# Cross-attention of a decoder layer in 64-row halves, with the keys stored twice and the probabilities as the stationary operand

### What is the reference?

```python
def xattn(x, mem, mask, rms_scale, q_w, kv_w, out_w):     # B,T,S = 32,112,375; 4 heads of 64, one KV head
    xn, mn = rmsnorm(x, rms_scale), rmsnorm(mem, rms_scale)
    q = einsum('BTD,NDH->BTNH', xn, q_w)
    k, v = einsum('BSD,cKDH->cBSKH', mn, kv_w)
    q, k = rope(q, arange(S, T + S)) * 64 ** -0.5, rope(k, arange(S))
    logits = einsum('BTKGH,BSKH->BKGTS', q, k)
    probs = softmax(where(mask, logits, -2.38e38))
    return einsum('BTNH,NHD->BTD', einsum('BKGTS,BSKH->BTKGH', probs, v), out_w)

x = x + attn(layernorm(x), Wq, Wk, Wv)                    # self-attention, 16 heads of 16
x = x + xattn(layernorm(x), ctx, mask, ...)
x = x + ffn(layernorm(x), ...)                            # 8 experts, each token goes to one
```

### What does the change do?

Keys are stored twice, on partitions 0 to 63 and 64 to 127, queries as two heads above each other. The f32 cross scores of a context tile become two products of 64 rows by 224 columns, one in each half of the array. In the bf16 pass for the maximum the mask is added by a second product of 64 rows; in the f32 pass the mask is the per-partition bias of the exponential, brought onto partitions by three products of one column each. The probabilities become the stationary operand of the values product, twelve products of 65 columns each, whose results lie with tokens on partitions, so that the copy and the four transposes behind it go. The queries take two transposes, not four. In TensorE's order the third context tile moves behind the context projection, and the values product moves from ahead of the transposes of the normed tokens (`x2_turn`) to behind them.

```diff
             def q_turn(b):
                 pe.wait_ge(Z["dve_rope"], b + 1)
-                for g in range(G):
-                    mm = turn(qxT_ps[:, g * T:(g + 1) * T], qrot[:, g * GD:(g + 1) * GD], T, GD)
+                for c in range(GP):
+                    mm = turn(qxT_ps[:, c * T:(c + 1) * T], qrot[:, c * P:(c + 1) * P], T, P)
...
+                pe.wait_ge(Z["act_mask"], b + 1)
                 for t in range(KT):
-                    mm = turn(kxT_ps[:, KP * t:KP * t + KP], krot[:, t, :], KP, GD)
+                    mm = turn(kxT_ps[:, KP * t:KP * t + KP], krot[:, t, :, :].rearrange("p a d -> p (a d)"), KP, P)
+                for t in range(KT):
+                    mm = pe.matmul(kxT_ps[:, S + t:S + t + 1], mask_add[:, KP * t:KP * t + P], first_row[:, 0:1],
+                                   start=True, stop=True)
...
             def cross_max(b, u, S_on):
...
                 for n in range(2):
-                    g = 2 * u + n
-                    mm = pe.matmul(U[u][0:T, n, 0:S], top(qxT[:, g * T:(g + 1) * T]), top(kxT[:, :]),
-                                   start=True, stop=True)
+                    rows = slice(GD * n, GD * n + GD)
+                    pe.matmul(U[u][0:T, n, 0:S], top(qxT[rows, u * T:(u + 1) * T]), top(kxT[rows, 0:S]),
+                              start=True, stop=False)
+                for n in range(2):
+                    rows = slice(GD * n, GD * n + GD)
+                    mm = pe.matmul(U[u][0:T, n, 0:S], ones[rows, 0:T], mask_add[rows, 0:S], start=False, stop=True)
...
+            def xs_region(t, n):
+
+                return U[t % 2][0:KP, n, GW * (t // 2):GW * (t // 2) + GW]
+
+            def cross_scores(t):
+                for n in range(2):
+                    rows = slice(GD * n, GD * n + GD)
+                    pe.matmul(xs_region(t, n), kxT[rows, KP * t:KP * t + KP], qxT[rows, :], start=True, stop=False)
+
+            def cross_shift(t):
+                for n in range(2):
+                    mm = pe.matmul(xs_region(t, n), ones[0:T, 0:KP], neg_diagx[:, GW * n:GW * n + GW],
+                                   start=False, stop=True)
+                mm.then_inc(Z["pe_xexp"], 1)
+
             def cross_exp(b):
+                pe.wait_ge(Z["dve_xmax"], 2 * (b + 1))
+                cross_scores(0)
+                cross_scores(1)
                 pe.wait_ge(Z["pool_Dx"], b + 1)
-                for t in range(KT):
-                    dst = U[t // 2][0:KP, t % 2, 0:G * T]
-                    pe.matmul(dst, kxT[:, KP * t:KP * t + KP], qxT[:, :], start=True, stop=False)
-                    mm = pe.matmul(dst, ones[0:T, 0:KP], neg_diagx, start=False, stop=True)
-                    mm.then_inc(Z["pe_xexp"], 1)
+                cross_shift(0)
+                cross_shift(1)
+
+            def cross_exp_last(b):
+                pe.wait_ge(Z["act_xexp"], KT * b + 1)
+                cross_scores(2)
+                cross_shift(2)
...
                 pe.wait_ge(Z["act_xexp"], KT * (b + 1))
                 pe.wait_ge(Z["dve_x1"], b + 2 if C_on else b + 1)
-                for t in range(KT):
-                    mm = pe.matmul(pvxT_ps, vx[:, t, :], probx[:, t, :], start=(t == 0), stop=(t == KT - 1))
+                for g in range(G):
+                    at = GW * (g % 2) + T * (g // 2)
+                    for t in range(KT):
+                        mm = pe.matmul(pvx_ps[:, g, :], probx[:, t, at:at + T], vx[:, t, :],
+                                       start=(t == 0), stop=(t == KT - 1))
                 mm.then_inc(Z["pe_xpv"], 1)
-
-            def pvx_turn(b):
-                pe.wait_ge(Z["act_pvx"], b + 1)
-                for g in range(G):
-                    mm = turn(pvx_ps[:, g, :], pvxT[:, g * T:(g + 1) * T], R, T)
-                mm.then_inc(Z["pe_pvx"], 1)
...
                 if C_on:
                     kv(C)
                 if L_on:
+                    cross_exp_last(L)
+                if C_on:
+                    x2_turn(C)
+                if L_on:
                     cross_pv(L, C_on)
-                if C_on:
-                    x2_turn(C)
                 if S_on:
                     self_max(S, 0)
                 if C_on:
                     q_proj(C)
                 if S_on:
                     self_max(S, 1)
-                if L_on:
-                    pvx_turn(L)
                 if C_on:
                     k_turn(C)
...
                     act.activation(probx[:, t, :].rearrange("p (n w) -> p n w", n=2),
                                    U[t % 2][0:KP, :, GW * (t // 2):GW * (t // 2) + GW], ACT.Exp,
                                    bias=kxT[0:KP, S + t:S + t + 1], scale=GD ** -0.5).then_inc(Z["act_xexp"], 1)
...
+            def mask_op(b):
                 act.wait_ge(Z["ld_mask"], 16 * (b + 1))
+                act.wait_ge(Z["pe_xmax"], 2 * b)
+                act.wait_ge(Z["pe_kT"], b)
+                act.activation(mask_add[:, 0:S], mask_rows[:, :], ACT.Copy, bias=-BIG, scale=BIG)\
                    .then_inc(Z["act_mask"], 1)
```

More of the change, by code:

```diff
@@ L39 @@
 R = GD + 1
+GP = G // 2
+GW = GP * T
 def constants():
@@ L152, in decoder @@
         pvT = carve(P, [VG, T])
-        kxT = carve(R, [S])
-        qxT = carve(R, [G * T])
+        kxT = carve(P, [S + KT])
+        qxT = carve(P, [GP * T])
         vx = carve(KP, [KT, R])
-        mask_row = carve(R, [S], U8)
+        mask_rows = carve(P, [S], U8)
+        mask_add = carve(P, [S + KT], BF16)
+        first_row = carve(P, [2], BF16)
         nm = carve(T, [H])
@@ L170, in decoder @@
         krb = carve(KP, [KT, GD])
-        krot = carve(KP, [KT, GD])
+        krot = carve(KP, [KT, 2, GD])
         enc = carve(T, [D])
         encT = carve(P, [KC, T])
-        pvxT = carve(R, [G * T])
         redT = carve(HD, [T])
@@ L238, in decoder @@
         q_ps = b4[0:T, 0:D]
-        qxT_ps = b4[0:GD, 0:G * T]
-        pvxT_ps = b5[0:R, 0:G * T]
+        qxT_ps = b4[:, 0:GW]
         pvx_ps = b5[0:T, 0:G * R].rearrange("p (g r) -> p g r", g=G)
@@ L248, in decoder @@
         kv_ps = b7[0:KP, 0:KT * 2 * GD].rearrange("p (k n) -> p k n", k=KT)
-        kxT_ps = b7[0:GD, 0:S]
+        kxT_ps = b7[:, 0:S + KT]
         x3T_ps = b7[:, 0:KC * T].rearrange("p (k t) -> p k t", k=KC)
@@ L269, in decoder @@
                  "pe_xT", "pe_x2T", "pe_qk", "pe_v", "pe_q", "pe_smax", "pe_qT", "pe_xmax", "pe_sexp", "pe_x3T",
-                 "pe_xexp", "pe_red", "pe_pv", "pe_logit", "pe_xpv", "pe_pvT", "pe_pvx", "pe_kv", "pe_encT", "pe_kT", "pe_out",
+                 "pe_xexp", "pe_red", "pe_pv", "pe_logit", "pe_xpv", "pe_pvT", "pe_kv", "pe_encT", "pe_kT", "pe_out",
                  "act_xT", "act_x2T", "act_kT", "act_v", "act_qT", "act_sexp", "act_x3T", "act_xexp", "act_red",
-                 "act_sq", "act_kxT", "act_pvT", "act_pvx", "act_encT",
+                 "act_sq", "act_kxT", "act_pvT", "act_encT",
                  "dve_qexp", "dve_rope", "dve_x3", "dve_smax", "dve_xmax", "dve_x1", "dve_bn2", "dve_bn1", "dve_bn3",
@@ L310, in context @@
                 sp.wait_ge(Z["act_mask"], b)
+                sp.wait_ge(Z["ones_ready"], 1)
                 plain(sp)
-                sp.dma_start(mask_row[GD:R, :], a["mask"][b]).then_inc(Z["ld_mask"], 16)
+                sp.dma_start(mask_rows[0:GD + 1:GD, :], a["mask"][b].to_broadcast([2, S])).then_inc(Z["ld_mask"], 16)
             def context_rows(b):
@@ L597, in iteration @@
                 if L_on:
-                    cross_pv(L, C_on)
+                    cross_exp_last(L)
                 if C_on:
                     x2_turn(C)
+                if L_on:
+                    cross_pv(L, C_on)
                 if S_on:
@@ L772, in q_copy @@
                 act.wait_ge(Z["pe_xexp"], KT * b)
-                copy(qxT[0:GD, :], qxT_ps).then_inc(Z["act_qT"], 1)
+                copy(qxT[:, :], qxT_ps).then_inc(Z["act_qT"], 1)
             def self_exp(b, c):
@@ L787, in cross_exp @@
                 act.wait_ge(Z["pe_xpv"], b)
+                act.wait_ge(Z["act_kxT"], b + 1)
                 for t in range(KT):
                     act.wait_ge(Z["pe_xexp"], KT * b + t + 1)
-                    act.activation(probx[:, t, :], U[t // 2][0:KP, t % 2, 0:G * T], ACT.Exp,
-                                   scale=GD ** -0.5).then_inc(Z["act_xexp"], 1)
+                    act.activation(probx[:, t, :].rearrange("p (n w) -> p n w", n=2),
+                                   U[t % 2][0:KP, :, GW * (t // 2):GW * (t // 2) + GW], ACT.Exp,
+                                   bias=kxT[0:KP, S + t:S + t + 1], scale=GD ** -0.5).then_inc(Z["act_xexp"], 1)
             def red_copy(b):
@@ L796, in red_copy @@
                 copy(redT[:], redT_ps).then_inc(Z["act_red"], 1)
[L798 to L801, removed]
             def enc_copy(b):
@@ L810, in k_copy @@
                 act.wait_ge(Z["pe_xexp"], KT * b)
-                copy(kxT[0:GD, :], kxT_ps).then_inc(Z["act_kxT"], 1)
+                act.wait_ge(Z["act_xexp"], KT * b)
```

(23 more changed lines are left out.)

### What did one profiled run look like?

How to read it: one execution, slowest core, us unless ns; L and a number is a source line. 1 busy time by engine, 2 the same in 40 slices (tenths; PEclk the granted TensorE clock), 3 DMA queues, 4 the chain that set the end, 5 groups by cost and what they waited for, 6 DMA issues and landing times.

```text
span 1004.7 us, 23423 instructions
## 1 busy us (share of the span) xinstructions
PE 926.3 (92%) x6586; PEld 678.4 (68%) x6587; DVE 508.1 (51%) x1587; ACT 500.7 (50%) x1412; POOL 281.3 (28%) x466
## 2 busy tenths in 40 slices
PE   4799999999999999999999999986199999999994
PEld 2566666666666666666666666653189999999993
DVE  3567677666777677767767677743211111111110
ACT  1445655555555655565555655541145455544551
POOL 2223333333333333333333333221102121221211
PEclk9999999999999999999999999976589999999998
DMA  4222232223222232222121112530301112111110
GB/s 139 77 57 82 68 100 79 81 65 87 84 83 72 69 102 74 80 66 64 50 63 44 57 51 63 172 146 9 119 27 56 52 47 58 44 54 48 49 52 13
DMA packets 30489, 70.45 MB, mean 70 GB/s; under 512 B 4978, under 2 KB 13697, under 8 KB 30210
## 3 DMA queue, kind: packets, MB, share of 16 engines
q1 hardware_dynamic: 23874, 53.43, 17.8%
q0 software_dynamic: 6016, 15.68, 5.0%
q10 hardware_dynamic: 576, 1.05, 0.3%
HBM read 56.72 MB, written 14.32 MB: 71 GB/s over the span
## 4 chain that ended last, share of the span: by engine, by line
PE 75%; DVE 7%; issue 4%; ACT 4%; DMA 1%; SPq 1%; POOL 0%; DVEq 0%; ACTq 0%; POOLq 0%
PE pair L674 13%; PE bank L685 12%; PE pair L499 8%; PE bank L527 7%; PE bank L428 5%; PE pair L485 5%; PE bank L397 4%; PE bank L441 3%; DVE arena L998 3%; PE pair L491 3%; PE bank L512 3%; PE bank L545 3%; ACT mem L778 2%; PE bank L388 2%; PE pair L500 2%
## 5 line engine op out<-in xcount | busy, mean ns | idle before, releaser
L717 ACT ACTIVATE arena<-bank 128x224 f32<-128x224 f32 (+7 forms) x387 | 147.9, 407 | 274.9 <-PE bank L388 96.7
L674 PEld LDWEIGHTS pair<-arena 128*128 128x128 f32 x1120 | 134.8, 197 | 6.2 <-issue 4.5
L674 PE MATMUL pair<-arena 128*128 128x128 f32 x1120 | 135.3, 280 | 3.9 <-ACT arena L717 3.9
L685 PE MATMUL bank<-mem,arena 128*128 x560 | 126.8, 379 | 0.4 <-ACT arena L907 0.4
L1295 POOL TENSOR_SCALAR_AFFINE_SELECT mem<-arena 112x896 bf16<-112x896 f32 x64 | 64.8, 1012 | 193.2 <-DVE arena L998 168.5
L388 PE MATMUL bank<-ident,arena 112*128 112x112 f32 (+4 forms) x736 | 98.2, 260 | 16.5 <-DVE arena L939 13.1
L685 PEld LDWEIGHTS bank<-mem,arena 128*128 128x128 f32 x560 | 103.7, 190 | 13.6 <-issue 0.6
L907 ACT ACTIVATE arena<-pair,arena 128x128 f32<-128x128 f32 x280 | 76.2, 384 | 63.3 <-PE bank L685 61.4
L388 PEld LDWEIGHTS bank<-ident,arena 112*128 112x128 f32 (+4 forms) x736 | 75.8, 131 | 42.3 <-issue 33.7
L499 PE MATMUL pair<-arena 65*125 65x448 f32 x192 | 96.1, 583 | 4.6 <-POOL neg_diagx L1304 4.6
L1369 POOL DMA_INDIRECT out_x<-out_row,out_token x35 | 34.7, 993 | 213.1 <-DVE out_token L1241 206.9
(11 more groups left out here) (140 smaller groups left out, 1465.2 us busy)
## 6 DMA issues: line engine op xcount, KB each, us to landing
arena<-in_ctx SPq DMA_DIRECT2D x32, 375.0 KB
ctxT<-in_ctxT SPq DMA_DIRECT2D x32, 375.0 KB, 3.0
mem<-in_w SPq DMA_DIRECT2D x20, 512.0 KB, 6.5
mem<-in_w SPq DMA_DIRECT2D x2, 3072.0 KB, 12.4
arena<-sorted_x POOLq DMA_DIRECT2D x35, 129.0 KB, 2.4
arena<-sorted_x SPq DMA_DIRECT2D x35, 128.0 KB, 2.1
mem<-in_x SPq DMA_DIRECT2D x32, 112.0 KB, 5.8
sorted_x<-pad SPq DMA_DIRECT2D x5, 257.0 KB, 4.7
```

The source lines that it names most:

```text
L674: mm = pe.matmul(hT_ps[odd][:, k, :], w1_now[:, c, P * k:P * k + P], xsT[:, c, :], start=(c == 0), stop=(c == KC - 1))
L685: mm = pe.matmul(y_ps, hidT[:, k, :], w2[:, e, FC + k, :], start=False, stop=(k == FC - 1))
L717: return act.activation(dst, src, ACT.Copy)
```

### What were the times without the change?

| what | value |
|---|---|
| median of the runs | 1000.08 us |
| the profiled execution, its span | 1006.32 us, 1004.7 us |
| busy over the span: PE, DVE, ACT, POOL | 926.3, 508.1, 500.7, 281.3 us |
| cross scores in f32 (L499, 65x448), 96 products in 192 instructions | 96.1 us busy |
| self scores in f32 (L485, 64x448), 128 products in 256 instructions | 56.6 us busy |
| cross values (L527, 125x448), 96 products in 192 instructions | 80.0 us busy |

### Did it help?

The edit cost 2.6% of the run time.

The kernel after takes 1022.79 us (median of 4 runs, 1021.12 to 1029.46), the kernel before 999.0 us beside it: a ratio of 1.0255, with a 95% interval of 1.0205 to 1.0305. It is slower by 24 us. One of the four executions of the kernel before took 3157.01 us and is left out of the ratio, so the ratio is a little larger than that of the two medians.

A forecast was written before the change was run, and what follows sets the result against it. A cycle through TensorE and VectorE of 20.43 + 0.3 us was to replace TensorE's bound, the saved work becoming idle time; over 31 iterations +9 us, less a little at the ends, gave 1006 us, range 978 to 1028 us.

The forecast's parts named there:

- The cycle it named: Through TensorE and VectorE, normed tokens to next normed tokens: 20.43 + 0.3 us an iteration, replacing TensorE's bound.
- an iteration of 20.43 + 0.3 us, part of the delay taken up because the queries come sooner: Period of the cycle through both engines: grows 0.3 us, earlier queries absorbing part of a 0.5 us delay.
- The slack of about 1.6 us: Normed tokens, ready at 401.77, wait until 403.44 for their transposes on TensorE; the values product fills that time.
- The delay was put at some 0.5 us: Self maximum: 401.77, plus about 0.6 for hand-over and transposes, plus about 2.1, so some 0.5 us later.
- The outcome that was priced at 1035 us: Small values products take 0.11 us each, delay 1.1 us, time 1035 us; slower by over 2%: chance 0.25.
- the delay acts through VectorE's self maximum: Values product behind the transposes delays the self maximum; VectorE then works nearly without a gap to the self scores.
- TensorE loses about 2 us of work per iteration: TensorE, whole iteration: shorter cross scores, fewer transposes and the new values product together remove about 2 us.
- The f32 scores with their shifts: Cross scores, 1.00 us per 65x448 against 0.44 us in halves: three context tiles save about 1 us after overhead.
- The transposes priced at 0.76 us: TensorE's transposes behind the values product: all of their 0.76 us was expected to go.
- The values product, put at 2.0 to 2.4 us: 24 instructions of 65 columns, priced from seven that took 0.76 us with their tail, against 2.42 us before.
- the other way out, 955 us with TensorE as the bound: VectorE's chain shifts freely, some 1.5 us per iteration kept, 955 us; faster by over 2%: chance 0.21.

### Why was the prediction right in its range and wrong in its verdict?

The forecast was 1006 us, no change within 2%, with a range of 978 to 1028 us; measured were 1022.79 us and a loss of 2.5%. The cycle it named is the one that costs the time, but the cost was put at a third of its size: 0.3 us an iteration where 0.89 us were measured. The range holds the measured time by its width, not by the sum behind it.

**The main cause: the values product was moved onto the cycle.** The cycle runs from the normed tokens (VectorE) through TensorE's transposes, self maxima and self scores to the output projection, and back through VectorE's chain to the next normed tokens. Its length is the period, the time of one iteration. Each piece as the trace of each kernel has it, in us ("rest" is the period less the two pieces):

| kernel | normed tokens to transposes | transposes to self scores | rest | period | time |
|---|---|---|---|---|---|
| before | 1.67 | 4.85 | 13.91 | 20.43 | 999.0 |
| after | 0.15 | 7.26 | 13.91 | 21.32 | 1022.8 |
| before, order swapped | 0.15 | 7.18 | 13.88 | 21.21 | 1020.0 |
| after, product behind both self maxima | 0.14 | 7.17 | 13.92 | 21.23 | 1022.2 |
| before, new values product alone | 1.73 | 4.85 | 13.92 | 20.50 | 1004.3 |
| after, product ahead of the transposes | 2.33 | 4.85 | 13.92 | 21.10 | 1014.8 |
| the same, gap filled | 1.96 | 4.85 | 13.92 | 20.73 | 1004.3 |

With the order alone swapped in the old kernel, no product changed, the time was 1019.98 us: 20.5 of the 24 us. With all new products, the values product back ahead of the transposes, and the wait for the last exponential filled with a third of the context projection, it was 1004.34 us. Ahead of the transposes the product fills a time in which TensorE would wait for the normed tokens; behind them it lengthens a stretch that everything waits for. All stages overlap in 27 iterations (3 to 29 in the kernel's loop), and 27 times 0.89 us is 24 us, the measured loss. That it comes out so exactly is partly luck: the same reckoning gives 18 us for the product ahead of the transposes, which lost 15.3 us, and 8 us for the gap filled, which lost 3.4 us.

The rows of one iteration, before and then after: the transposes and the first self maximum on TensorE, and VectorE's reduction of that maximum, behind which the self scores come.

```profile
403.44 0.36 PE L388 MATMUL bank<-ident,arena 112*128 112x112 f32 x2
403.73 0.42 PE L457 MATMUL pair<-arena,mem 64*112 64x112 bf16 x8
404.19 1.09 DVE L998 TENSOR_REDUCE arena<-pair 112x8 f32<-112x896 f32 x1 [0.88 <-PE pair L457]
408.29 1.76 PE L485 MATMUL pair<-mem,arena 64*112 64x448 f32 x8 [0.25 <-DVE arena L998]
```

```profile
419.32 0.39 PE L391 MATMUL bank<-ident,arena 112*128 112x112 f32 x2 [0.89 <-DVE arena L966]
419.55 2.54 PE L559 MATMUL bank<-arena,probx 125*112 125x65 f32 x24
422.02 0.42 PE L464 MATMUL pair<-arena,mem 64*112 64x112 bf16 x8
422.48 1.09 DVE L1025 TENSOR_REDUCE arena<-pair 112x8 f32<-112x896 f32 x1 [1.44 <-PE pair L464]
426.58 1.76 PE L495 MATMUL pair<-mem,arena 64*112 64x448 f32 x8 [0.29 <-DVE arena L1025]
```

**The step "an iteration of 20.43 + 0.3 us, part of the delay taken up because the queries come sooner" failed in its size.** The slack of about 1.6 us was right (1.67), and so was its being used up (0.15 left). The delay was put at some 0.5 us, from 0.6 us for hand-over and transposes and 2.1 us for the product. Yet before, the self maximum starts only 1.96 us behind the end of the normed tokens (401.77 to 403.73), so these two terms give 0.74 us. Measured were 0.38 and 2.47 us (419.17 to 419.55 to 422.02): 2.85 us, and a delay of 0.89 us. And nothing was taken up: from VectorE's reduction to the self scores it is 4.10 us in both kernels (404.19 to 408.29, 422.48 to 426.58), and VectorE works through it nearly without a gap. The four transposes behind the values and two query transposes did go from that stretch, but TensorE then stood waiting for VectorE's reduction (0.29 us at the self scores) and for the normalized output (0.16 us). The outcome that was priced at 1035 us, products of 0.11 us an instruction and a delay of 1.1 us, came nearest: measured were 0.103 us and 0.89 us.

**The reason given for it, that the delay acts through VectorE's self maximum, was too narrow.** It describes the kernel after. But with the product moved behind both self maxima, so that VectorE's reduction was not delayed by it, the time was 1022.17 us, the same. In that kernel VectorE's reduction starts 1.65 us behind the transposes, not 3.16 us, and TensorE's own work fills the 7.17 us up to the self scores but for 0.18 us, with no wait for VectorE at the self scores.

**The step "TensorE loses about 2 us of work per iteration" was wrong.** Its busy time per iteration went from 20.07 to 20.00 us. Busy time counts the tail of the last product ahead of a wait (the two shifts at 418.03 are busy for 0.41 us, while four of them start within 0.43 us, 436.93 to 437.36), and after has more waits, so starts tell more. From the self scores round to the transposes of the normed tokens, TensorE took 20.43 - 4.85 = 15.58 us before, 2.25 us of it for the values product: 13.33 us for the rest. After, it was 21.32 - 7.26 = 14.06 us, less about 1.07 us from the end of the third context tile's shifts (418.03, two at 0.11 us) to the transposes (419.32): 12.99 us. So 0.34 us went there, and the values product took 0.22 us of it back. What went from the 4.85 us between transposes and self scores counts for nothing, as VectorE ends that stretch.

Three terms were mis-sized, by start-to-start times. The f32 scores with their shifts took 2.94 us for three context tiles (417.37 to 420.31), and now 1.39 us for two (414.65 to 416.04) and 0.82 us for the third, read where no wait follows it (400.66 to 401.48 in the kernel with the gap filled): 0.73 us saved, not about 1. The transposes priced at 0.76 us were seven instructions, three of them the key transposes that stay; four went. The values product, put at 2.0 to 2.4 us against 2.42 us, took 2.47 against 2.25 us; its price came from those transposes, which took 0.09 us each (405.64 to 406.24 for seven), while each of its f32 instructions took 0.103 us. So the other way out, 955 us with TensorE as the bound, was not there: an estimate from the numbers above, for the product ahead of the transposes and no gap, is 20.43 - 0.34 + 0.22 = 20.31 us, or 3 us less than before over 27 iterations.

Two groups of the trace after show what half the columns save. Both are pairs of f32 products of 64 rows in the two halves of the array:

```profile
426.58 1.76 PE L495 MATMUL pair<-mem,arena 64*112 64x448 f32 x8 [0.29 <-DVE arena L1025]
...
435.97 1.03 PE L512 MATMUL pair<-arena 64*125 64x224 f32 x8
...
435.97 0.68 PEld L512 LDWEIGHTS pair<-arena 64*125 64x125 f32 x8 [0.17 <-issue]
```

Eight instructions of 448 columns take 1.69 us to the next group (426.58 to 428.27), 0.21 us each; eight of 224 columns take 0.96 us (435.97 to 436.93), 0.12 us each, where half would be 0.105. The 65-column ones take 2.47/24 = 0.10 us, and 128 columns cost 1.41/12 = 0.12 us (context projection, 416.04 to 417.45). So in this kernel the time per f32 instruction stops falling near 0.1 us. What sets that floor was not tried. The Trainium skill, "TensorE: Matmul & The Clock Gate", section "LDWEIGHTS (loading the stationary operand)", gives a load as its columns over 1.2 in ns, thus an estimated 93 ns for 112 columns and 104 ns for 125; the trace agrees in size, with 103 ns for an instruction whose load has 112 columns.

What stays open: 3.4 us (1004.34 against 1000.97 us) are left when the order is mended and the gap filled. The period is still 0.3 us longer than before. TensorE's recorded wait for the last exponential, 0.27 us, is of that size; by starts it is about 0.42 us (401.48, four instructions at 0.12 us, to 402.37), but no run took it away altogether. Nor is it shown why 0.3 us over 27 iterations cost 3.4 us and not 8. The mask products and the doubled keys were not tried alone.

### What carries over to other kernels?

In a software pipeline, an engine that is 98% busy (TensorE here, 58.94 of 60 us) is not thereby the bound in every stretch: find what the work at hand is covering, by the time between a producer's end and its consumer's start (here 1.67 us), before it is moved past that consumer. Price a move and a saving separately: a swap of two neighbours that removes no work cost 20.5 us here, and removed transposes gave back nothing in the stretch where TensorE waits for VectorE at its end (4.85 us with them and without). Splitting f32 products into narrower ones needs a price per instruction from the narrowest product of the same kind, not from a transpose (0.103 us against 0.09 us here).

### What had not been expected of the hardware

- A transpose in f32 is one instruction and an f32 product two: 128 instructions for 128 transposes of 65 rows (13.9 us busy), 192 for 96 products of 448 columns (96.1 us busy).
- The exponential of 448 columns that reads two banks and takes a per-partition bias from the keys' tile takes 631 ns (mean of 96), where one bank and no bias took 544 ns. Which of the two costs the 87 ns was not tried.
- Three one-column bf16 products with 128x128 stationary operands cost little: busy 7.2 us in all 96, or 0.22 us an iteration, and 0.09 us from the first of them to the next group (424.14 to 424.23).
